# Graph attention with eight heads of 64: both masks for three source tiles in place of two

## The chip, the core and the metric

The program runs on one core of a Trainium2 chip. The metric is the device time of one execution in microseconds; lower is better. A core has TensorE (matrix products), VectorE, ScalarE, GpSimd and SyncE, each with a queue of its own that it works through in order. Engines wait for each other by semaphores.

## The reference

A graph network with 1354 nodes, 256 features and a symmetric adjacency matrix runs four layers one after another. The second one holds the graph attention with eight heads of 64 that is changed here:

```
def _gat_heads(x, adj_mask, W, a):
    Wh = jnp.einsum('nf,hfo->hno', x, W)
    src = jnp.einsum('hno,ho->hn', Wh, a[:, :O])
    dst = jnp.einsum('hno,ho->hn', Wh, a[:, O:])
    e = jax.nn.leaky_relu(src[:, :, None] + dst[:, None, :], ALPHA)
    e = jnp.where(adj_mask[None, :, :], e, NEG)
    attn = jax.nn.softmax(e, axis=-1)
    return jnp.einsum('hnm,hmo->hno', attn, Wh)
```

For a source node j and an output node i the exponential of the leaky ReLU is one product of two factors where the sum is positive and another product where it is negative. So the softmax over neighbours becomes sums over two sets of neighbours: those on the one side of the kink and those on the other. A mask of zeros and ones names each set, and TensorE multiplies masks by scaled values.

## The kernel before

The 1354 nodes are 11 tiles of 128 (NT = 11, the last one partly filled). The stage in question is `gat_wide_heads`, called once, with H = 8 heads and O = 64. It keeps values with a column of ones, so V1 = 65, and splits each value in a high and a low 16-bit half. For each head there are six blocks of 65 columns in `vv`: two (high and low) scaled by the one factor, two that are the negative of the other scaling, and two of the other scaling itself.

The output nodes stand in two chunks: chunk 0 has output tiles 0 to 5 (768 columns), chunk 1 has tiles 6 to 10 (586 valid columns). For each head and chunk:

- TensorE makes the "row" (L1042): the threshold of each output node, spread over 128 partitions, in PSUM. That of the next head is made right behind the first output tile of a chunk (`rows`).
- VectorE (`masks`, L1216) makes the mask `neg` for all 11 source tiles, one instruction each: compare the row with the source's number, multiply by the adjacency. It waits until TensorE has done the same chunk of the head before.
- ScalarE copies the row to SBUF (`copy_row`, L1170). Then `compare` (L1172 to L1181) makes, for the "flipped" source tiles alone, the opposite mask: one Relu per tile with a scale of 2 to the 40th and a bias (L1177), then one Tanh over all of them (L1180). In its program `compare(h + 1, c)` stands behind the evictions of chunk c of head h.
- GpSimd (`flip`, L1119) multiplies that by the adjacency, one instruction per flipped tile. The result is `pos`.
- For each output tile TensorE adds over the 11 source tiles t. A plain tile takes two matmuls: `neg` with four blocks (260 columns, L1063), then the adjacency `g.AT` with two blocks (130 columns, L1065), since the other set is all neighbours less `neg`. A flipped tile takes two matmuls of 130 columns: `neg` with two blocks (L1070) and `pos` with two blocks (L1072). Four PSUM banks (NB = 4) take the output tiles in turn.
- ScalarE evicts each output tile to `parts` (L1195); on that `agg_out` counts.

Per head GpSimd also runs, in this order of its program: `select(h + 2)` (L1101), `flip(h + 1, 0)`, `total(h)` (L1084, L1087, L1090: parts of head h added, scaled, written back to `val`), `scaled(h + 2)` (L1105), `flip(h + 1, 1)`, `low(h + 2)` (L1112). The three steps of `total` wait for the last eviction of head h. The last head's `total` is VectorE's. `high` (L1160) and `negate` (L1164) are ScalarE's share of `vv`; TensorE begins a head only after its `negate`. At the start ScalarE runs `high(0)`, `compare(0, 0)`, `compare(0, 1)`, `negate(0)` in this order.

`head_pairs` runs the heads; the order of the work is that of each engine's program, written out by hand, and nothing else plans it. With heads of 32 a later layer uses another function, `gat_narrow_heads`, which the change doesn't touch.

Of the kernel before, what the change touches and what calls it, by code (L numbers as in the profile page):

```python
# [15 lines left out]
NT = (N + 127) // 128  # L16
# [727 lines left out]
def gat(nc, g, tag, inT, KT, space, H, O, val):  # L744
# [11 lines left out]
    with ExitStack() as ctx:  # L756
        s = Scope(nc, ctx, tag)
        b = Graph()
        b.wa = s.sb("wa", [128, KT, 2 * H], F32)
        b.sd = s.sb("sd", [128, NT, 2 * H], F32)  # L760
        b.hj = s.sb("hj", [128, NT, H], F32)
        b.hjn = s.sb("hjn", [128, NT, H], F32)
        b.hjp = s.sb("hjp", [128, NT, H], F32)
        b.f = s.sb("f", [128, NT, 2, H], F32)
        b.ri = s.sb("ri", [128, NT, H], F32)

        b.row = s.sb("row", [128, NP], F32R)
        b.val = val
        gat_prelude(nc, g, tag + "p", inT, KT, w, ab, H, O, b)
        near = nc.values_load(g.near[0:1, 0:1], min_val=0, max_val=1)  # L770
        with nc.If(near == 1):
            if H > 1 and O < 64:
                gat_narrow_heads(nc, g, tag + "h", H, O, b, space)
            elif H > 1:
                gat_wide_heads(nc, g, tag + "h", H, O, b, space)
            else:
                gat_one_head(nc, g, tag + "h", O, b)
        with nc.Else():
            gat_rowwise(nc, g, tag + "r", inT, KT, w, H, O, b)
# [205 lines left out]
def gat_wide_heads(nc, g, tag, H, O, b, space):  # L985
# [8 lines left out]
    NB = 4  # L994
    NG = NT
    tiles_of = [range(0, 6), range(6, NT)]
    flipped = [NT - 2, NT - 1]
    F = len(flipped)
    plain = NT - F
    val, hj = b.val, b.hj  # L1000
# [1530 lines left out]
```

How the kernel before makes its waits and increments, by code:

```python
    def wait(self):  # L60
        self.eng.wait_ge(self.sem, self.n)
# [36 lines left out]
        @block.sync  # L98
        def _(sp):
            for i, (lo, hi) in enumerate(X_PIECES):
                sp.dma_start(g.x[:, lo:hi, :],
                             x_dram[lo * 128:hi * 128, :].rearrange("(t p) f -> p t f", p=128)).then_inc(x_in[i], 16)
            sp.wait_ge(cleared, 1)
            sp.dma_start(g.x[0:TAIL, NT - 1, :], x_dram[(NT - 1) * 128:N, :]).then_inc(x_in[-1], 16)
            for t in range(NT):
                k = adjacency_rows(t)
                sp.dma_start(adj.slot[t][0:k, :], adj_dram[t * 128:t * 128 + k, :]).then_inc(adj.arrived[t], 16)
# [1 line left out]
        @block.gpsimd  # L109
        def _(pool):
            fills = [(g.x[64:128, NT - 1, :], 0.0), (g.ident[:, :], 0.0), (g.ident16[:, :], 0.0)]
            for n, (region, value) in enumerate(fills):
                pool.memset(region, value).then_inc(cleared, 1)
                pool.wait_ge(cleared, n + 1)
            for m in (g.ident, g.ident16):
                pool.affine_select(out=m[:, :], in_=m[:, :], compare_op=ALU.not_equal, fill=1.0, base=0,
                                   pattern=[[-1, 128]], channel_multiplier=1).then_inc(ident_ok, 1)
            more = [(g.A[:, :, N:NP], 0.0), (g.A[64:128, NT - 1, 0:N], 0.0), (g.ones[:, :], 1.0),
                    (adj.degree[:, :], 1.0), (g.fewest[:, :], 0.0)]
            pool.wait_ge(ident_ok, 2)
            for n, (region, value) in enumerate(more):
```

## Time and profile before

| | us |
|---|---|
| median of 3 runs | 1192.67 (1192.65 to 1193.92) |
| profiled execution | 1193.63 |
| its span, first to last instruction | 1191.8 |
| the stage: first matmul to last eviction | 212.3 to 375.5 |
| granted TensorE clock, mean over the span | 0.928 |

| engine | busy us over the whole span |
|---|---|
| TensorE, matmuls | 1017.9 |
| TensorE, weight loads | 792.1 |
| VectorE | 694.6 |
| ScalarE | 451.4 |
| GpSimd | 253.2 |

Two things are to be kept apart when this is read. The shares over the whole span say little of the stage, which is 14% of it; GpSimd above all works nearly only in the two attention stages with eight heads. And a matmul's duration is longer than the distance to the next one, as they overlap in the array: what a matmul costs is the distance from start to start. In the timeline a row is one instruction or several alike in a row: start, length, engine, line, operation, output and inputs, count, and in brackets the idle time before it with what ended it.

### The profile page before, as it was taken

The page shows a single profiled execution, that of the slowest core. Times are in us where ns is not written, and L with a number is a line of the kernel's source. Part 1 is how long each engine was busy: PE and PEld are TensorE (multiplying, and loading weights), DVE is VectorE, ACT ScalarE, POOL GpSimd, SP SyncE. Part 2 cuts the span into 40 slices and gives each one's busy share as a digit, 9 for nine tenths or more (in the row PEclk, how much of TensorE's full clock was granted, in tenths as well). Part 3 has the DMA queues.
Part 4 walks back from the last instruction along what each step waited for, and adds up shares of the span by engine and source line. Part 5 has one row for each costly group of instructions (what it writes and reads, how often), then busy time and mean ns, then how long its engine had stood idle before and what let it go on. Part 6 is the DMA issues. An engine that isn't in the chain of part 4 may idle for free. (4 is left out here: it accounts for less than half of the span.)

```text
span 1191.8 us, 19356 instructions
## 1 busy us (share of the span) xinstructions
PE 1017.9 (85%) x7490; PEld 792.1 (66%) x7490; DVE 694.6 (58%) x1128; ACT 451.4 (38%) x763; POOL 253.2 (21%) x190
## 2 busy tenths in 40 slices
PE   4899974899996879979899999999999967378883
PEld 4688832799995657837468577685776845268882
DVE  4373266889894646034525446355463537699964
ACT  5641045666662521053323233332332223544532
POOL 1000002688882000020100000000000020167870
PEclk9799987899998998979799999999999988779997
DMA  7000010000000000050000000000000000000001
GB/s 295 7 1 1 1 37 0 2 1 0 0 1 29 2 0 1 1 160 1 1 1 1 1 0 0 0 0 0 0 0 1 1 18 3 0 2 1 0 2 48
DMA packets 14630, 18.40 MB, mean 15 GB/s; under 512 B 4346, under 2 KB 12434, under 8 KB 14556
## 3 DMA queue, kind: packets, MB, share of 16 engines
q1 hardware_dynamic: 14284, 17.20, 4.3%
q8 instruction: 41, 0.67, 0.2%
q14 instruction: 33, 0.27, 0.1%
q10 hardware_dynamic: 272, 0.26, 0.1%
HBM read 16.07 MB, written 1.39 MB: 15 GB/s over the span
## 5 line engine op out<-in xcount | busy, mean ns | idle before, releaser
L1216 DVE SCALAR_TENSOR_TENSOR gat8h_neg<-gat8h_row,gat_hj,g_AT 128x586 f16<-128x586 f32 (+1 forms) x176 | 146.9, 914 | 20.1 <-PE gat8h_ag L1072 15.6
L1063 PE MATMUL gat8h_ag<-gat8h_vv,gat8h_neg 128*128 128x260 f16 x792 | 146.1, 276 | 10.3 <-ACT gat8h_vv L1164 10.3
L1065 PE MATMUL gat8h_ag<-gat8h_vv,g_AT 128*128 128x130 f16 x792 | 141.2, 221 | 0.0
L2055 PE MATMUL steps_sums<-g_AT,ggnns_nm 128*128 128x512 f16 (+1 forms) x660 | 131.3, 358 | 7.5 <-DVE ggnns_nm L2280 4.8
L2082 PE MATMUL steps_gate<-steps_uv,ggnns_gw 128*128 128x512 f32 (+1 forms) x540 | 125.8, 372 | 0.0
L1434 DVE SCALAR_TENSOR_TENSOR gat3h_neg<-gat3h_row,gat_hj,g_AT 128x1354 f16<-128x1354 f32 x72 | 111.2, 1621 | 8.2 <-ACT gat3h_copied L1395 7.8
L2055 PEld LDWEIGHTS steps_sums<-g_AT,ggnns_nm 128*128 128x128 f16 x660 | 63.9, 99 | 72.2 <-DVE ggnns_nm L2280 5.9
L1307 PE MATMUL gat3h_ag<-gat3h_vv,gat3h_neg 128*128 128x132 f16 x968 | 95.3, 225 | 17.8 <-POOL gat3h_neg L1352 9.6
L2082 PEld LDWEIGHTS steps_gate<-steps_uv,ggnns_gw 128*128 128x128 f32 x540 | 95.6, 189 | 16.4
L1307 PEld LDWEIGHTS gat3h_ag<-gat3h_vv,gat3h_neg 128*128 128x128 f16 x968 | 90.8, 100 | 22.2 <-POOL gat3h_neg L1352 10.7
L1308 PE MATMUL gat3h_ag<-gat3h_vv,g_AT 128*128 128x66 f16 x968 | 94.4, 197 | 0.0
L1063 PEld LDWEIGHTS gat8h_ag<-gat8h_vv,gat8h_neg 128*128 128x128 f16 x792 | 77.6, 98 | 23.3 <-DVE gat8h_neg L1216 10.6
L1742 POOL TENSOR_TENSOR g_x<-g_x,g_m2b 128x256 f32<-128x256 f32 x11 | 7.5, 720 | 395.1 <-POOLq L47 395.1
L1308 PEld LDWEIGHTS gat3h_ag<-gat3h_vv,g_AT 128*128 128x128 f16 x968 | 90.4, 99 | 0.0
L2243 DVE SCALAR_TENSOR_TENSOR steps_gate<-ggnns_deg,ggnns_bias,steps_gate 128x512 f32<-128x512 f16 (+1 forms) x90 | 59.8, 689 | 51.7 <-PE steps_gate L2082 51.5
L2082 PE MATMUL steps_gate<-steps_st,ggnns_gw 128*128 128x512 f32 (+1 forms) x360 | 84.2, 369 | 0.0
L1065 PEld LDWEIGHTS gat8h_ag<-gat8h_vv,g_AT 128*128 128x128 f16 x792 | 77.6, 98 | 0.0
L2082 PEld LDWEIGHTS steps_gate<-steps_st,ggnns_gw 128*128 128x128 f32 x360 | 64.2, 189 | 10.9
L1195 ACT ACTIVATE gat8h_parts<-gat8h_ag 128x260 f32<-128x260 f32 x88 | 33.9, 385 | 66.3 <-PE gat8h_ag L1072 65.9
L2221 DVE SCALAR_TENSOR_TENSOR steps_uv<-steps_sums,steps_uv 128x512 fp32r<-128x512 f32 (+1 forms) x30 | 18.9, 629 | 68.8 <-ACT steps_uv L2153 67.8
L489 PE MATMUL cosl_ag<-cos_wh,cos_space 128*128 128x257 f32 x242 | 54.8, 388 | 1.8 <-DVE g_x L560 1.8
L1484 PE MATMUL gat1h_ag<-l_val,gat1h_pt 128*128 128x257 f32 x242 | 55.0, 391 | 0.7 <-DVE gat1h_pt L1502 0.7
(372 smaller groups left out, 1850.7 us busy)
## 6 DMA issues: line engine op xcount, KB each, us to landing
cos_space<-in_adj_dram SPq DMA_DIRECT2D x6, 677.0 KB, 15.9
cos_early<-in_adj_dram SPq DMA_DIRECT2D x4, 677.0 KB, 10.7
out_dram<-g_x SPq DMA_DIRECT2D x5, 256.0 KB
g_x<-in_x_dram SPq DMA_DIRECT2D x2, 512.0 KB, 5.3
l_mw<-in_L_lin_dram SPq DMA_DIRECT2D x2, 512.0 KB, 4.1
pre_wst<-in_r_WT_dram SPq DMA_DIRECT2D x1, 768.0 KB, 6.9
pre_wst<-in_z_WT_dram SPq DMA_DIRECT2D x1, 768.0 KB, 8.7
pre_wst<-in_h_WT_dram SPq DMA_DIRECT2D x1, 768.0 KB, 8.8
```

Source lines behind the costliest of these rows:

```text
L489: mm = pe.matmul(ag[r % 4][:, 0:D + 1], pt[c][:, t, off:off + 128], wh[:, t, :], start=t == 0, stop=t == NT - 1)
L1063: pe.matmul(out[:, 0:4 * V1], neg[c][:, t, off:off + 128], vv[e][:, t, 0:4, :], start=t == 0, stop=False)
L1065: pe.matmul(out[:, 2 * V1:4 * V1], g.AT[:, t, i * 128:(i + 1) * 128], vv[e][:, t, 4:6, :], start=False, stop=False)
L1195: act.activation(parts[e][:, i, :, :], ag[i % NB][:, 0:4 * V1].rearrange("p (q o) -> p q o", o=V1), ACT.Copy).then_inc(agg_out, 1)
L1216: dve.scalar_tensor_tensor(out=neg[c][:, t, 0:valid[c]], in0=line(c), scalar=hj[:, t, bass.ds(h, 1)], in1=g.AT[:, t, starts[c]:starts[c] + ...
L1307: pe.matmul(out, neg[e][:, t, off:off + 128], vv[e][:, t, 0:4, :], start=t == 0, stop=False)
L1308: mm = pe.matmul(out[:, 2 * V1:4 * V1], g.AT[:, t, off:off + 128], vv[e][:, t, 4:6, :], start=False, stop=t == NT - 1)
L1434: dve.scalar_tensor_tensor(out=neg[e][:, t, 0:N], in0=line(e), scalar=hj[:, t, bass.ds(h, 1)], in1=g.AT[:, t, 0:N], op0=ALU.is_ge, op1=ALU ...
L1484: mm = pe.matmul(ag[r % NB][:, 0:V1], pt[c][:, t, (r % 4) * 128:(r % 4 + 1) * 128], b.val[:, t, :], start=t == 0, stop=t == NT - 1)
L2055: mm = pe.matmul(sums[number[("sum", c, m)] % 2][:, 0:w], nm[p][:, t, f * 128:(f + 1) * 128], adj[:, t, a:a + w], start=t + p == 0, stop=t ...
L2082: mm = pe.matmul(out[:, 0:w], wp[:, k, col], x, start=start and n == 1, stop=stop and n == 3 * len(ks))
L2243: dve.scalar_tensor_tensor(out=gate[m][:, 0:w], in0=deg[:, side, a:a + w], scalar=bias[:, side, m:m + 1], in1=gate[m][:, 0:w], op0=ALU.mul ...
```

## The change

`flipped` gets a third member: source tiles 8, 9 and 10 in place of 9 and 10. F becomes 3 and `plain` 8; every loop over F or `plain` follows.

```
-    flipped = [NT - 2, NT - 1]
+    flipped = [NT - 3, NT - 2, NT - 1]
     F = len(flipped)
     plain = NT - F
```

In words: for each head and chunk ScalarE runs three Relus and a Tanh over three tiles, GpSimd three products, and TensorE, for each output tile, 8 plain pairs (260 + 130 columns) and 3 flipped pairs (130 + 130). VectorE's masks stay 11 per chunk. `negate` covers 8 tiles in place of 9, the two `pos` buffers grow by half, and a copy that fills a pad (L1127) covers three tiles.

## Rows read from the trace of the kernel before

**Rows 1.** One period: length; busy (count) of PE, PEld, DVE, ACT, POOL; clock; DMA
```profile
265.84:286.06 20.22, 20.22 (x249) 18.52 (x248) 18.36 (x23) 13.17 (x23) 17.23 (x11) 1.00 0.00 0
```

**Rows 2.** Waits between 225 and 350 us: total us, times, longest
```profile
DVE gat8h_neg L1216 <- PE gat8h_ag L1072: 15.6, 7, 4.4
POOL l_aw L1084 <- ACT gat8h_parts L1195: 13.8, 6, 2.8
```

**Rows 3.** Timeline of TensorE, one output tile, then a row product
```profile
282.00 0.27 PE L1063 MATMUL gat8h_ag<-gat8h_vv,gat8h_neg 128*128 128x260 f16 x1
...
283.54 0.22 PE L1070 MATMUL gat8h_ag<-gat8h_vv,gat8h_neg 128*128 128x130 f16 x1
...
283.77 0.27 PE L1063 MATMUL gat8h_ag<-gat8h_vv,gat8h_neg 128*128 128x260 f16 x1
...
287.28 0.51 PE L1042 MATMUL gat8h_row<-gat_row,gat8h_sel 128*128 128x512 f32 x2
287.63 0.29 PE L1063 MATMUL gat8h_ag<-gat8h_vv,gat8h_neg 128*128 128x260 f16 x1
```

**Rows 4.** Timeline of GpSimd, one head
```profile
289.96 3.23 POOL L1119 TENSOR_TENSOR gat8h_pos<-gat8h_pos,g_AT 128x768 f16<-128x768 f16 x2
295.39 2.75 POOL L1084 TENSOR_TENSOR l_aw<-gat8h_parts 128x1430 f32<-128x1430 f32 x1 [2.20 <-ACT gat8h_parts L1195]
...
301.84 2.63 POOL L1105 TENSOR_TENSOR g_hT<-l_val,gat_f 128x1430 f32 x1 [0.28 <-POOL l_val L1090]
304.42 2.56 POOL L1119 TENSOR_TENSOR gat8h_pos<-gat8h_pos,g_AT 128x586 f16<-128x586 f16 x2
306.93 2.95 POOL L1112 TENSOR_TENSOR gat8h_vv<-g_hT,gat8h_vv 128x1430 f16<-128x1430 f32 x1
...
310.19 3.23 POOL L1119 TENSOR_TENSOR gat8h_pos<-gat8h_pos,g_AT 128x768 f16<-128x768 f16 x2
```

**Rows 5.** Timeline of ScalarE, same head
```profile
283.97 0.39 ACT L1195 ACTIVATE gat8h_parts<-gat8h_ag 128x260 f32<-128x260 f32 x1 [1.38 <-PE gat8h_ag L1072]
...
286.02 1.75 ACT L1177 ACTIVATE gat8h_pos<-g_hT,gat_hjp 128x768 bf16<-128x768 f32 x2
287.80 1.48 ACT L1180 ACTIVATE gat8h_pos<-gat8h_pos 128x1536 f16<-128x1536 bf16 x1
...
294.92 0.39 ACT L1195 ACTIVATE gat8h_parts<-gat8h_ag 128x260 f32<-128x260 f32 x1 [1.38 <-PE gat8h_ag L1072]
295.21 1.45 ACT L1177 ACTIVATE gat8h_pos<-g_hT,gat_hjp 128x586 bf16<-128x586 f32 x2
296.69 1.18 ACT L1180 ACTIVATE gat8h_pos<-gat8h_pos 128x1172 f16<-128x1172 bf16 x1
```

**Rows 6.** Timeline of VectorE, first head and a later one
```profile
202.41 18.36 DVE L1216 SCALAR_TENSOR_TENSOR gat8h_neg<-gat8h_row,gat_hj,g_AT 128x768 f16<-128x768 f32 x22 [4.56 <-ACT g_hT L1170]
...
285.84 18.36 DVE L1216 SCALAR_TENSOR_TENSOR gat8h_neg<-gat8h_row,gat_hj,g_AT 128x768 f16<-128x768 f32 x22 [1.86 <-PE gat8h_ag L1072]
```

**Rows 7.** Timeline of ScalarE, start of stage and ends of head 0
```profile
210.89 1.16 ACT L1164 ACTIVATE gat8h_vv<-gat8h_vv 128x1170 f16<-128x1170 f16 x1
...
225.07 0.39 ACT L1195 ACTIVATE gat8h_parts<-gat8h_ag 128x260 f32<-128x260 f32 x1
...
234.25 0.39 ACT L1195 ACTIVATE gat8h_parts<-gat8h_ag 128x260 f32<-128x260 f32 x1 [1.38 <-PE gat8h_ag L1072]
```

**Rows 8.** Timeline of TensorE, first matmul of the stage
```profile
212.29 0.40 PE L1063 MATMUL gat8h_ag<-gat8h_vv,gat8h_neg 128*128 128x260 f16 x1 [10.27 <-ACT gat8h_vv L1164]
```

**Rows 9.** Stage of the narrow heads by stretch, columns as in Rows 1
```profile
1080.00:1085.00 5.00, 3.78 (x59) 3.63 (x58) 5.00 (x4) 3.08 (x3) 4.44 (x4) 0.75 0.00 0
1085.00:1090.00 5.00, 5.00 (x104) 5.00 (x102) 5.00 (x4) 1.28 (x3) 1.89 (x2) 0.91 0.00 0
...
1095.00:1100.00 5.00, 3.02 (x66) 3.02 (x67) 4.53 (x3) 3.49 (x4) 4.47 (x4) 1.00 0.00 0
```

**Rows 10.** Waits of the stage of the narrow heads
```profile
PE gat3h_ag L1307 <- POOL gat3h_neg L1352: 9.6, 7, 2.1
```

## Prediction

> **What bounds the kernel now.** I read in this order: the busy time of one period, the waits of the stage, then the timeline of each engine over the same head.
>
> The stretch of one period shows TensorE busy 20.22 of 20.22 us at full clock (granted 1.00, that is 2.4 GHz), VectorE 18.36, GpSimd 17.23 and ScalarE 13.17 [rows 1]. That busy share alone proves little, since matmul durations overlap; the distances do. One output tile takes from 282.00 to 283.77, 1.77 us, with no hole, and a row product 0.35 us more [rows 3]. Eleven tiles are 19.47 us and two row products at least 0.70, together 20.2. The period is 20.23 by GpSimd's timeline (289.96 to 310.19) [rows 4]. So in the steady heads TensorE is the bound and nothing else is.
>
> The others wait for it. VectorE waits 1.86 us per head for TensorE before its masks [rows 6], 15.6 us in 7 times with a longer first one [rows 2]. GpSimd waits 2.20 us per head for the last eviction of the head before it begins its total [rows 4], 13.8 us in 6 times [rows 2]. Two reserves are thus small: VectorE has 1.86 us in 20.23, GpSimd has 2.20. The change takes from TensorE, adds nothing to VectorE, and puts its price on ScalarE and GpSimd. So the question is whether 2.20 us will do.
>
> **Part 1, TensorE.** In a tile nine plain pairs take 282.00 to 283.54, 0.171 us each, and two flipped pairs take 283.54 to 283.77, 0.115 each [rows 3]. One pair changes sides: 0.056 us less per tile, 0.62 per head of 11 tiles, 4.9 over 88 tiles. With nothing else in the way the period would be 19.6 us. The number of matmuls and weight loads stays.
>
> **Part 2, ScalarE.** A third Relu costs 0.89 us in chunk 0 (286.02 to 287.80 for two) and 0.74 in chunk 1 (295.21 to 296.69 for two). The Tanh takes 1.48 us for 1536 columns and 1.18 for 1172, 0.82 ns a column, so 768 more cost 0.63 and 586 more cost 0.48 [rows 5]. Together 2.74 us per head on an engine that is busy 13.17 of 20.23 [rows 1], and `negate` gets 0.12 shorter (a ninth or so of 1.16 [rows 7]). In the steady heads this is hidden as work. Queued behind the longer compare are the evictions of the next chunk and `copy_row`. TensorE has four banks, all evicted when the chunk begins, and four tiles give it 6.9 us; compare 0 will take 3 x 0.89 + 2.11 = 4.8. That cover holds with 2 us to spare; were it gone, up to that much per head would show.
>
> At the start it is not hidden. TensorE's first matmul at 212.29 waits for ScalarE's `negate` [rows 8], which began at 210.89 [rows 7] behind both compares of head 0. These grow by 2.74 us and `negate` shrinks by 0.12: TensorE starts 2.6 us later. VectorE's 11 masks of chunk 0 begin at 202.41 and do not need this [rows 6]; they are there in time either way.
>
> **Part 3, GpSimd.** Per head it does 20.23 - 2.20 = 18.03 us of work, small holds included. A third product costs 1.61 us in chunk 0 (half of 3.23) and 1.26 in chunk 1 (half of 304.42 to 306.93) [rows 4]: 2.87 us. Then 18.03 + 2.87 = 20.90 us per head. That is above TensorE's new 19.6 and above the old period of 20.23. GpSimd becomes the bound, 0.67 us per head slower than now.
>
> A second way to count gives nearly the same. From the start of a head's last eviction (294.92) it is 0.47 us to the total, 9.03 us from there (295.39) to the products of chunk 1 (304.42) [rows 4, 5], and three of these end 3.8 us later. TensorE needs the third in the first tile of chunk 1. After it come the last pair (0.12), the row product (0.35), four tiles of 1.71 (6.85) and 0.20 to the eviction (283.77 to 283.97 [rows 3, 5]). The sum is 20.8 us from eviction to eviction. TensorE alone would reach that first tile's end some 1.2 us earlier, and it will stand there, for a product at L1072.
>
> **What stays.** VectorE's masks take the same 18.36 us in the first head and a later one [rows 6], and 20.9 - 18.36 leaves it 2.5 us to wait. The grown copy of the pad costs GpSimd some 0.1 us before the stage's first matmul and is off the path.
>
> A rule against giving GpSimd more is weighed here. The Trainium skill, page "GPSIMD Engine Reference", section "Key points", says that GpSimd shares its SBUF interfaces with VectorE and contends with VectorE instructions that have two SBUF inputs. The masks have one input in SBUF and one in PSUM, and the rows agree that they take no harm: 18.36 us in both heads [rows 6]. By the row the sum gets nothing for it; if the rule bit, more product time would lengthen the masks, and only beyond 2.5 us per head would the time follow.
>
> **The sum, head by head.** Before, head 0's last eviction starts at 234.25 [rows 7], those of the next six heads each 20.23 later.
> 1. Start: +2.6.
> 2. Head 0: TensorE is free to run, -0.6. Its last eviction starts at 236.2 or so (+2.0).
> 3. Head 1: chunk 0 of head 0 is done by the eviction at 225.07 [rows 7], now 225.07 + 2.6 - 0.3 = 227.4. The compare begins 0.28 later and takes 4.8, to 232.5; three products take 4.8, to 237.3. So the total begins at 237.3 and not at 236.7. Then 9.03 + 3.8 + 0.12 + 0.35 + 6.85 + 0.20 = 20.35: 257.6 for an eviction that was at 254.48. That is +3.1 so far.
> 4. Heads 2 to 6: 5 x 0.67 = 3.35, so +6.45.
> 5. Head 7 has no total and no `scaled` ahead of its products, so TensorE runs free: -0.6.
> The result is +5.8 us. Against the profiled execution's 1193.63 that is 1199.4, and its span would be 1197.6. That execution stands 0.96 above the median of the runs, 1192.67; from there it is 1198.5.
>
> **Bounds.** The lengths come from rows of this very stage and repeat from head to head, so the sum is uncertain by what lies between its two loops (20.8 or 20.9, five times: 0.5 us), by the wake-up of TensorE after a stall, and by where the clock rises in head 0. There the first matmul takes 0.40 us against 0.27 later [rows 3, 8], which is the low clock (1.2 GHz), and a tile at that level would cost up to 1.77 more; a later start could move that by 1.5 us either way. That gives 1196.5 to 1201. Below that only a rival reaches.
>
> **Rivals.**
> - The clock falls in the new stalls (slower still). TensorE now runs the steady heads at 1.00; it would stand about 1.2 us in each of six heads. In the narrow heads it waits 9.6 us in 7 times for GpSimd, up to 2.1 [rows 10]. In most of these the clock stays up, as from 1095 with TensorE busy 3.02 of 5; once it is 0.75 and then 0.91 over 10 us [rows 9]. That is 5 x 0.25 + 5 x 0.09 = 1.7 us of full speed. (0.5 is the low level, so 0.25 of a stretch missing means half of it at 1.2 GHz.) Each fall costs up to 1.7 us, as GpSimd's next total waits for TensorE's end with hardly any slack. One fall gives 1200.2, six give 1208.7. Against it: a stall comes after full activity and is shorter than the longest there. The Trainium skill, page "TensorE: Matmul & The Clock Gate", section "A second HAM failure mode: psum-queue depth-cycling", tells of frequent small idles between groups of matmuls that make the clock swing between its levels. By that rule this rival holds in full.
> - GpSimd doesn't become the bound. If two more products per head cost under 2.87 - 1.3 = 1.57 us instead of 2.87, TensorE stays the bound at 19.6: +2.6 - 8 x 0.62 = -2.4 from the start's delay and the savings, 1190.3. It decides at 2.20 us added (the reserve), where the period is the old one, and the full gain needs 1.57. All products in the timelines are alike in length, which speaks against it. The start alone costs half of TensorE's gain even here.
> - The start hides its 2.6 us as well, and TensorE stays the bound: -4.9, 1187.8. Against it stands that the first matmul waits for ScalarE by name [rows 8].
> - Two bounds at once: stalls of TensorE delay evictions and masks, which delay products further, beyond the loops counted. This would give some 1 us more per head, 1204 to 1206.
>
> **How the numbers follow.** The forecast as summed: 0.70. The clock falls at least once: 0.14. Loops that lengthen each other: 0.05. GpSimd not the bound: 0.08. That and a hidden start: 0.03. The predicted time is 1198.5. The range is 1196.5 to 1203: the forecast's own, and the clock's rival up to two or three falls. 0.2% (2.4 us, about what a measurement of this kernel can tell from no change) puts slower above 1195.1 and faster below 1190.3. Slower has the first three cases, 0.89. The fourth sits at the edge between same and faster and goes mostly to same: same 0.07, faster 0.04.
>
> **What would show it.** After the change: GpSimd's total at L1084 no longer waits for an eviction in heads 1 to 5 (13.8 us before). TensorE waits at L1072 for GpSimd's L1119, about 1.2 us in each of six heads; before there is no such wait. The distance from head to head is 20.9 us. The first matmul comes at 214.9. VectorE's wait grows to about 2.5 us per head. Wrong would be: a period of 19.6, a product under 1.2 us in chunk 0, a first matmul at 212.3, or a granted clock below 1.00 after 220 us.

## The result, and the profile after

The kernel after takes 1199.62 us (median of 5 runs, 1197.63 to 1200.54) against 1192.67 before: 1.0052 times as long, 95% interval 1.0037 to 1.0067. The change costs 7 us by the medians and 6.2 us by the ratio, whose interval is 4.4 to 8.0 us. The forecast was 1198.5, in a range from 1196.5 to 1203.

The profiled execution of the kernel after took 1200.54 us, with a span of 1198.8 us at a mean clock of 0.926. Two periods, columns as in [rows 1]:

```profile
275.43:296.29 20.86, 19.90 (x249) 18.04 (x247) 18.34 (x23) 15.51 (x24) 20.05 (x14) 1.00 0.00 0
296.29:317.16 20.87, 19.90 (x249) 18.04 (x247) 18.37 (x23) 15.51 (x24) 20.05 (x13) 1.00 0.00 0
```

One head takes 20.87 us. GpSimd is busy 20.05 of it, and the rest of its time is the small holds between the steps of `total`. TensorE is no longer full, 19.90. ScalarE went from 13.17 to 15.51, VectorE stays at 18.36. The clock is at 1.00 here and in every stretch from 222 to 384 us. The waits between 225 and 362 us show the same (total us, times, longest):

```profile
DVE gat8h_neg L1216 <- PE gat8h_ag L1072: 21.3, 8, 7.1
...
PEld gat8h_ag L1070 <- POOL gat8h_pos L1119: 6.1, 6, 1.1
PE gat8h_ag L1070 <- POOL gat8h_pos L1119: 6.1, 7, 1.0
POOL gat8h_pos L1119 <- ACT gat8h_pos L1180: 1.7, 1, 1.7
```

GpSimd's wait for an eviction ahead of its total, 13.8 us in [rows 2], is not among them. A wait of TensorE for GpSimd's product has taken its place, up to 1.0 us each. GpSimd's single wait of 1.7 us for the Tanh is in head 0, where item 3 of the forecast's sum has it. VectorE waits 2.5 us per head, as forecast. GpSimd's timeline over one head answers to [rows 4]:

```profile
296.29 4.83 POOL L1119 TENSOR_TENSOR gat8h_pos<-gat8h_pos,g_AT 128x768 f16<-128x768 f16 x3
301.11 2.76 POOL L1084 TENSOR_TENSOR l_aw<-gat8h_parts 128x1430 f32<-128x1430 f32 x1
...
307.56 2.62 POOL L1105 TENSOR_TENSOR g_hT<-l_val,gat_f 128x1430 f32 x1 [0.28 <-POOL l_val L1090]
310.14 3.81 POOL L1119 TENSOR_TENSOR gat8h_pos<-gat8h_pos,g_AT 128x586 f16<-128x586 f16 x3
...
317.16 4.83 POOL L1119 TENSOR_TENSOR gat8h_pos<-gat8h_pos,g_AT 128x768 f16<-128x768 f16 x3
```

The products stand there three by three, 4.83 and 3.81 us long, and `total` at 301.11 starts with no idle time. TensorE at the first tile of chunk 1 of one head:

```profile
291.67 0.22 PE L1070 MATMUL gat8h_ag<-gat8h_vv,gat8h_neg 128*128 128x130 f16 x1
...
291.88 0.23 PE L1070 MATMUL gat8h_ag<-gat8h_vv,gat8h_neg 128*128 128x130 f16 x1
...
293.13 0.23 PE L1070 MATMUL gat8h_ag<-gat8h_vv,gat8h_neg 128*128 128x130 f16 x1 [0.96 <-POOL gat8h_pos L1119]
293.20 0.22 PE L1072 MATMUL gat8h_ag<-gat8h_vv,gat8h_pos 128*128 128x130 f16 x1
293.24 0.50 PE L1042 MATMUL gat8h_row<-gat_row,gat8h_sel 128*128 128x512 f32 x2
```

The first product is there when TensorE comes to it. The second costs it 0.1 us (its pair starts 0.21 us behind the first, where 0.115 is usual). For the third, which GpSimd ends at 293.08, it waits 0.96 us; then come the last pair and the row product. From start to start the three pairs take 1.23 us more than pairs without a wait would, and 1.2 was forecast. The wait is booked at L1070, the first matmul of the pair, since the semaphore is waited for ahead of both.

The start of the stage answers to [rows 7]: ScalarE's compares of head 0, `negate`, and the first two evictions.

```profile
206.04 2.56 ACT L1177 ACTIVATE gat8h_pos<-g_hT,gat_hjp 128x768 bf16<-128x768 f32 x3
208.63 2.12 ACT L1180 ACTIVATE gat8h_pos<-gat8h_pos 128x2304 f16<-128x2304 bf16 x1
210.66 2.12 ACT L1177 ACTIVATE gat8h_pos<-g_hT,gat_hjp 128x586 bf16<-128x586 f32 x3
212.81 1.67 ACT L1180 ACTIVATE gat8h_pos<-gat8h_pos 128x1758 f16<-128x1758 bf16 x1
214.39 1.06 ACT L1164 ACTIVATE gat8h_vv<-gat8h_vv 128x1040 f16<-128x1040 f16 x1
219.15 0.39 ACT L1195 ACTIVATE gat8h_parts<-gat8h_ag 128x260 f32<-128x260 f32 x1 [3.70 <-PE gat8h_ag L1072]
...
221.76 0.39 ACT L1195 ACTIVATE gat8h_parts<-gat8h_ag 128x260 f32<-128x260 f32 x1 [1.05 <-PE gat8h_ag L1072]
```

Three Relus and a Tanh over three tiles stand there twice ahead of `negate`. The first matmul comes at 215.68. What ran ahead of the stage was 0.84 us later in this execution (first row product at 201.36, not 200.52), so the delay is 2.55.

The granted clock of the same stretch, before and then after (it is the last but two of the columns; 0.50 is the low level, 1.2 GHz):

```profile
214.00:216.00 2.00, 2.00 (x15) 1.58 (x14) 2.00 (x4) 0.21 (x1) 2.00 (x3) 0.61 0.00 0
```

```profile
218.00:220.00 2.00, 2.00 (x14) 1.56 (x12) 2.00 (x3) 0.49 (x2) 2.00 (x3) 0.50 0.00 0
220.00:222.00 2.00, 2.00 (x27) 1.86 (x26) 1.60 (x3) 0.94 (x2) 2.00 (x2) 0.99 0.03 8
```

Before, the first matmul comes at 212.29 and the clock rises between 214 and 216; after, it comes at 215.68 and the clock is low until 220.

It is best to count from the stage's first row product (L1042) to the start of its last eviction (L1195), since the rest of the program varies by itself. That is 174.54 us before and 180.87 after, +6.33. By heads, in us added to the start of a head's last eviction: head 0 +2.43, head 1 +3.59, head 6 +6.95, head 7 +6.33.

### The profile page after: what moved, and what is told of

It reads as the page before. It is cut to its first block and busy times, and to the rows that moved or that the text cites. A ratio compares the mean times of both kernels' runs of the same rounds, so it can differ in the third digit from the quotient of the medians.

```text
span 1198.8 us, 19410 instructions
## 1 busy us (share of the span) xinstructions
PE 1019.1 (85%) x7490; PEld 793.4 (66%) x7490; DVE 694.9 (58%) x1128; ACT 470.3 (39%) x779; POOL 275.8 (23%) x206
## 5 line engine op out<-in xcount | busy, mean ns | idle before, releaser
L1063 PE MATMUL gat8h_ag<-gat8h_vv,gat8h_neg 128*128 128x260 f16 x704 | 131.0, 276 | 12.8 <-ACT gat8h_vv L1164 12.8
L1065 PE MATMUL gat8h_ag<-gat8h_vv,g_AT 128*128 128x130 f16 x704 | 126.2, 221 | 0.0
L1063 PEld LDWEIGHTS gat8h_ag<-gat8h_vv,gat8h_neg 128*128 128x128 f16 x704 | 68.9, 98 | 24.7 <-DVE gat8h_neg L1216 13.2
L1119 POOL TENSOR_TENSOR gat8h_pos<-gat8h_pos,g_AT 128x768 f16<-128x768 f16 (+1 forms) x48 | 69.1, 1466 | 3.1 <-ACT gat8h_pos L1180 3.1
L1065 PEld LDWEIGHTS gat8h_ag<-gat8h_vv,g_AT 128*128 128x128 f16 x704 | 69.1, 98 | 0.0
L822 POOL MEMSET gat_row<- 128x1408 f32 x3 | 3.8, 1272 | 226.8 <-POOLq L47 226.8
```

The costliest lines, as they stand in the source:

```text
L1063: pe.matmul(out[:, 0:4 * V1], neg[c][:, t, off:off + 128], vv[e][:, t, 0:4, :], start=t == 0, stop=False)
L1065: pe.matmul(out[:, 2 * V1:4 * V1], g.AT[:, t, i * 128:(i + 1) * 128], vv[e][:, t, 4:6, :], start=False, stop=False)
L1119: pool.tensor_tensor(pos[c][:, n, 0:valid[c]], pos[c][:, n, 0:valid[c]], g.AT[:, plain + n, starts[c]:starts[c] + valid[c]], ALU.mult).the ...
```

## Experiments

The stage is counted as just said. The period is that of heads 2 to 5. "Behind" is from the start of the last eviction to the end of the span; stage, period and "behind" are those of one profiled execution. The ratio is to the kernel before on the same chip, with its 95% interval.

| kernel | stage | period | behind | time, ratio |
|---|---|---|---|---|
| before | 174.54 | 20.22 | 816.7 | 1192.67 |
| after | 180.87 | 20.87 | 816.6 | 1.0052 (1.0037 to 1.0067) |
| product only | 180.06 | 21.10 | 815.9 | 1.0041 (1.0027 to 1.0055) |
| ScalarE only | 177.67 | 20.22 | 816.5 | 1.0023 (1.0014 to 1.0032) |
| no third product | 173.96 | 19.84 | 817.4 | 1.0000 (0.9991 to 1.0010) |
| one flipped tile | 176.85 | 20.85 | 817.1 | 1.0042 (1.0026 to 1.0058) |
| three, early negate | 179.39 | 20.87 | 818.0 | 1.0028 (1.0018 to 1.0039) |
| two, early negate | 171.90 | 20.22 | 819.2 | 1.0004 (0.9995 to 1.0013) |
| three in chunk 0 only | 176.62 | 20.30 | 817.4 | 1.0024 (1.0014 to 1.0033) |
| same, early negate | 173.94 | 20.30 | 817.0 | 0.9991 (0.9982 to 1.0000) |
| same, a Tanh per tile | 171.27 | 19.88 | 822.3 | 0.9980 (0.9969 to 0.9990) |
| before again | 174.56 | 20.22 | 819.7 | one run, 1196.33 |
| after again | 180.96 | 20.87 | 816.3 | one run, 1200.66 |
| two, early negate again | 173.10 | 20.22 | 818.0 | one run, 1192.69 |

**GpSimd's product alone**, in the kernel before:

```
             def flip(h, c):
                 pool.wait_ge(steep_ok, C * h + c + 1)
+                pool.tensor_tensor(spare[c][:, 0:valid[c]], g.AT[:, plain - 1, starts[c]:starts[c] + valid[c]],
+                                   g.AT[:, plain, starts[c]:starts[c] + valid[c]], ALU.mult).then_inc(spare_ok, 1)
                 for n in range(F):
```

> The kernel before with one more product of GpSimd per head and chunk, of the same size and ahead of the real two, whose result nobody reads; ScalarE and TensorE as before. Theory (GpSimd's load per head sets the period): GpSimd has 20.90 us of work per head, and from one head's last eviction over total, scaled and three products to the next one it is 0.47 + 9.03 + 3.8 + 0.12 + 0.35 + 4 x 1.77 + 0.20 = 21.05 us against 20.23, in six heads: +4.9, so 1197.6. Rival (ScalarE's longer compare is what costs): 1192.7, as ScalarE does no more.

By the ratio this is 4.9 us slower, as expected, and the period is 21.10 against 21.05. In its GpSimd timeline nothing else is changed:

```profile
287.22 1.30 POOL L1119 TENSOR_TENSOR gat8h_spare<-g_AT 128x586 f16<-128x586 f16 x1
288.48 2.54 POOL L1122 TENSOR_TENSOR gat8h_pos<-gat8h_pos,g_AT 128x586 f16<-128x586 f16 x2
...
294.23 1.63 POOL L1119 TENSOR_TENSOR gat8h_spare<-g_AT 128x768 f16<-128x768 f16 x1
295.83 3.23 POOL L1122 TENSOR_TENSOR gat8h_pos<-gat8h_pos,g_AT 128x768 f16<-128x768 f16 x2
299.28 2.76 POOL L1085 TENSOR_TENSOR l_aw<-gat8h_parts 128x1430 f32<-128x1430 f32 x1 [0.22 <-ACT gat8h_parts L1198]
```

The rival, which put the cost on ScalarE and forecast no change, falls. Here the loop from eviction to eviction closes and not GpSimd's own sum: `total` at 299.28 still waits 0.22 us for an eviction.

**ScalarE's share alone**, in the kernel before (GpSimd's and TensorE's indices into `pos` are moved by one):

```
+    R = 3
...
-                for n in range(F):
+                for n in range(R):
                     act.activation(pos[c][:, n, 0:valid[c]].bitcast(BF16), copied[c], ACT.Relu,
```

> The kernel before, but ScalarE makes the third Relu and the Tanh over three tiles; the third tile's result is neither multiplied nor read, GpSimd and TensorE do what they did. Theory (GpSimd sets the period, ScalarE costs only at the start): the first matmul comes 2.7 us later, the period stays 20.23: 1195.4. Rival (ScalarE's compare delays evictions and products in every head): the full loss of the change and TensorE's gain on top, 1199.6 or more.

By the ratio this is 2.7 us slower, as the theory has it, and the period is that of before to 0.01 us. So in the kernel with two products the longer compare costs at the start only. The stage grew by 3.1: 2.66 is the later first matmul, and 0.4 came with the second output tile, where the clock rises later.

**The change without GpSimd's third product:**

```
-                for n in range(F):
+                for n in range(1, F):
                     pool.tensor_tensor(pos[c][:, n, 0:valid[c]], pos[c][:, n, 0:valid[c]],
```

> The kernel after, without GpSimd's product for source tile 8 (that tile's second mask stays unmultiplied by the adjacency, which leaves out part of the mask); TensorE waits for the Tanh there instead. Theory: GpSimd is back at 18.03 us per head, TensorE becomes the bound at 19.6 to 19.7 us: start +2.6, eight heads -0.62 each, so -2.4 and 1190.3. Rival (ScalarE): 1199 as after. Rival (VectorE's masks come late once TensorE is faster): a period above 19.8 and 1192 or more.

The time is that of before, 6 us less than after. The product was the cause of the long period. But the period is 19.84, not 19.6, and the gain of 2.4 us is not there. This is what the third expectation named: VectorE's masks. Its timeline and TensorE's at the same place, the first tile of chunk 0:

```profile
286.70 18.35 DVE L1219 SCALAR_TENSOR_TENSOR gat8h_neg<-gat8h_row,gat_hj,g_AT 128x768 f16<-128x768 f32 x22 [1.48 <-PE gat8h_ag L1075]
306.54 13.94 DVE L1219 SCALAR_TENSOR_TENSOR gat8h_neg<-gat8h_row,gat_hj,g_AT 128x768 f16<-128x768 f32 x16 [1.49 <-PE gat8h_ag L1075]
```

```profile
296.80 0.22 PE L1073 MATMUL gat8h_ag<-gat8h_vv,gat8h_neg 128*128 128x130 f16 x1
...
297.10 0.23 PE L1073 MATMUL gat8h_ag<-gat8h_vv,gat8h_neg 128*128 128x130 f16 x1
...
297.23 0.59 PE L1042 MATMUL gat8h_row<-gat_row,gat8h_sel 128*128 128x512 f32 x2
297.66 0.28 PE L1063 MATMUL gat8h_ag<-gat8h_vv,gat8h_neg 128*128 128x260 f16 x1
```

The 11 masks of chunk 0 take 10.2 us from 286.70, to 296.9, and TensorE's last pair comes at 297.10, 0.30 us behind the one before where 0.12 is usual. Then come the row product (0.43) and five tiles (8.6), and 0.3 us later VectorE may begin again at 306.54. That loop, 10.2 + 0.2 + 0.1 + 0.4 + 8.6 + 0.3 = 19.8 us, is longer than TensorE's own 19.6. A faster pair shortens only the five tiles in it. VectorE is busy 18.36, yet waits 1.48 in each round of a loop that it helps to set. This is read from the trace; no run changed the masks to test it.

**One flipped tile:**

```
-    flipped = [NT - 3, NT - 2, NT - 1]
+    flipped = [NT - 1]
```

> The same list one shorter than before: only tile 10 gets both masks. Theory: TensorE stays the bound with 20.23 + 0.62 = 20.85 us per head, the start comes 2.7 us earlier: 8 x 0.62 - 2.7 = +2.3, so 1195.0, with two as the best of one, two and three. Rival (each flipped tile costs more on the side engines than it gives TensorE at any number): faster than before, 1186 or so.

Stage and period are as expected (+2.31 us, 20.85), so TensorE is the bound there as before, and a flipped tile gives it 0.62 us per head in this direction too. The time missed: +5.0 us with an interval of 1.9 to either side, where +2.3 was expected. Its six runs fell in two groups, two near 1196 with a mean clock of 0.927 and 0.929, four near 1200 with 0.924 to 0.926. The profile is one of the lower group. What made the upper group is open.

**Three flipped tiles, `negate` of head 0 ahead of the second compare:**

```
             high(0, 0)
-            for c in range(C):
-                compare(0, c)
+            compare(0, 0)
             negate(0, 0)
+            compare(0, 1)
```

> The kernel after, with ScalarE's negate of head 0 moved ahead of the compare of chunk 1. Theory (2.6 us of the loss come from TensorE's late start behind both compares, the rest from GpSimd's period): the first matmul comes 3.8 us earlier, but its first tile then ends with GpSimd's third product of chunk 0, so some 3 us are won: ratio to before 1.0027, 1196 to 1197; the period stays 20.87. Rival (the start is hidden, GpSimd's chain would have delayed head 0 anyway): 1199.6 as after.

By the ratio this is 3.3 us slower than the kernel before, where the change as such is 6.2, so some 3 us came from that order, as expected. This is uncertain by 2 us or so, as the two ratios are from two chips. The profiled execution, the slowest of this kernel's eight (1201.21 us), shows more and less than that:

```profile
216.79 0.39 ACT L1195 ACTIVATE gat8h_parts<-gat8h_ag 128x260 f32<-128x260 f32 x1 [0.71 <-PE gat8h_ag L1072]
...
220.81 0.39 ACT L1195 ACTIVATE gat8h_parts<-gat8h_ag 128x260 f32<-128x260 f32 x1 [2.46 <-PE gat8h_ag L1072]
```

From its first row product the first tile is evicted 3.0 us earlier than in the kernel after, as expected. The second follows 4.02 us later, against 2.61 after and 2.20 in the kernel before. Granted clock in stretches of 2 us of the same execution:

```profile
218.00:220.00 2.00, 2.00 (x15) 1.60 (x14) 2.00 (x4) 0.35 (x1) 2.00 (x2) 0.50 0.04 8
220.00:222.00 2.00, 2.00 (x23) 1.84 (x21) 2.00 (x4) 0.39 (x1) 2.00 (x3) 0.77 0.00 0
```

TensorE is still at its low level (0.50, 1.2 GHz) until past 220, while it had matmuls since 212.60, with one wait of 0.55 us in the first tile, which ends at 216.36, right behind GpSimd's third product (216.30), as expected. So in this execution half of what the order wins was given back by the clock. Whether that belongs to this order or to this execution is not shown; the next kernel's two executions differ in the same place.

**The same order with two flipped tiles.** The edit is the one above, in the kernel before.

> The kernel before with the same move at the start. Theory: TensorE starts at 209.5 in place of 212.3, its first tile ends with VectorE's last mask near 212.8 in place of 215.6: -2.7, so 1190.0. Rival (the clock rises no earlier, so the early start is given back): within 1 us of before.

Both theories are half right. The stage is 2.64 us shorter in the first profile. The time isn't: 1.0004, and the interval leaves at most 0.6 us of gain. One more execution each of the kernel before, the one after and this one:

> The kernel before once more, unchanged, for its profile: how far the stretches ahead of and behind the stage differ between executions of the same code. Theory (they differ by 1 to 2 us with the clock's rises and falls, and the stage itself repeats): from first row product to last eviction 174.5 us again, the stretch behind it somewhere between 815 and 819. Rival (the stretch behind repeats to 0.2 us and follows the change): 816.7 again.

> The kernel after once more, unchanged, for the same reason. Theory: 180.9 us from first row product to last eviction again, the rest differs by 1 to 2 us. Rival: the rest repeats, 816.6.

> The kernel before with the early negate once more: its stage was 2.6 us shorter, yet its time was that of before. Theory (the shorter stage puts the later layers at other points of the clock's rises and falls, where they lose it again): 171.9 us in the stage, and behind it 818 to 819 again. Rival (chance of one execution): behind it 816 to 817.

The stage repeats to 0.02 us before and to 0.09 after; in the early-negate kernel it is 1.2 longer the second time, 1.0 of it in the second output tile, as above. There the first matmul comes at 211.54 in one execution and at 208.99 in the other, and the clock rises between 214 and 216 in both (0.89 and 0.83 in that stretch). What lies behind doesn't repeat. It was 816.7 and 819.7 in two executions of the kernel before:

```profile
375.06:1191.80 816.74, 693.28 (x4778) 521.92 (x4778) 448.93 (x681) 273.62 (x453) 114.56 (x92) 0.93 0.03 10
```

```profile
374.79:1194.50 819.71, 696.15 (x4778) 524.28 (x4778) 448.92 (x681) 273.44 (x453) 114.44 (x92) 0.92 0.03 10
```

VectorE, ScalarE and GpSimd did the same work to 0.2 us, TensorE was busy 2.9 us longer at a lower mean clock (0.92 against 0.93). In the kernel after it was 816.6 and 816.3, as its rival had it, in the early-negate kernel 819.2 and 818.0. What lies ahead of the stage varies too: its first row product comes at 202.34 and 199.79 in the early-negate kernel, at 200.52 and 200.23 in the kernel before. Two executions are too few to say that an early end of the stage makes the later layers slower. But the mean clock over the span was 0.9255 on average over the 11 runs of the early-negate kernel and 0.9276 over the 30 of the kernel before beside them. That the gain didn't reach the time is measured, and it went with a lower clock; why the clock was lower is open.

**Three flipped tiles in chunk 0 alone**, since GpSimd's reserve of 2.20 us would cover one product of 1.61:

```
+    few = [0, 1]
...
-                            if t < plain:
+                            if t < plain + few[c]:
...
-                for n in range(F):
+                for n in range(few[c], F):
                     pool.tensor_tensor(pos[c][:, n, 0:valid[c]], pos[c][:, n, 0:valid[c]],
```

> Three flipped tiles in chunk 0 and two in chunk 1. Theory: GpSimd has 18.03 + 1.61 = 19.64 us per head, TensorE 20.23 - 6 x 0.056 = 19.89, so TensorE stays the bound and wins 0.34 x 8 = 2.7; the start costs 0.89 + 0.63 = 1.5: -1.2, so 1191.5. Rival (any third product hurts): a period of 20.3 or more and 1194 or more.

It missed, and the rival came: the period is 20.30 and not 19.89, and by the ratio the kernel is 2.9 us slower than before, not 1.2 faster. GpSimd and ScalarE over one head:

```profile
284.21 2.63 POOL L1106 TENSOR_TENSOR g_hT<-l_val,gat_f 128x1430 f32 x1 [0.28 <-POOL l_val L1091]
...
293.27 4.84 POOL L1120 TENSOR_TENSOR gat8h_pos<-gat8h_pos,g_AT 128x768 f16<-128x768 f16 x3 [0.68 <-ACT gat8h_pos L1181]
298.06 2.77 POOL L1085 TENSOR_TENSOR l_aw<-gat8h_parts 128x1430 f32<-128x1430 f32 x1
...
304.52 2.63 POOL L1106 TENSOR_TENSOR g_hT<-l_val,gat_f 128x1430 f32 x1 [0.28 <-POOL l_val L1091]
```

```profile
286.88 1.42 ACT L1161 ACTIVATE gat8h_vv<-g_hT 128x1430 f16<-128x1430 f32 x1 [0.65 <-POOL g_hT L1106]
...
288.46 2.57 ACT L1178 ACTIVATE gat8h_pos<-g_hT,gat_hjp 128x768 bf16<-128x768 f32 x3
291.07 2.12 ACT L1181 ACTIVATE gat8h_pos<-gat8h_pos 128x2304 f16<-128x2304 bf16 x1
```

This is another loop. GpSimd's `scaled` begins at 284.21 and ends at 286.8. ScalarE's `high` waits for it (0.65 us) and holds an eviction behind it. Then come the eviction, three Relus, the Tanh, to 293.2. GpSimd waits 0.68 us for that, does three products, `total` at 298.06, and `scaled` again at 304.52, 20.31 us later. ScalarE's compare of chunk 0, 4.7 us, is fully on this path. In the kernel after the loop is there too, 0.6 us shorter than the 20.87 of GpSimd's sum: its Tanh ends at 295.67, and GpSimd comes to the products at 296.29.

```profile
293.55 2.12 ACT L1180 ACTIVATE gat8h_pos<-gat8h_pos 128x2304 f16<-128x2304 bf16 x1
```

**The same with the early negate:**

> The kernel with three flipped tiles in chunk 0 alone and the early negate together. Theory: the first tile ends with GpSimd's third product, 0.7 us earlier than before, and the period is 19.89: -2.7 - 0.7 = -3.4, so 1189.3. Rival (period not shortened): 1192.

The period is 20.30 again, so the rival came. The ratio 0.9991 is 1.1 us less than before, with an interval that reaches from 2.1 us less to no change; 3.4 less was expected.

**A Tanh per tile.** If that loop is right, the product must not wait for the whole compare:

```
                for k, n in enumerate(todo):
                    act.activation(pos[c][:, n, 0:valid[c]].bitcast(BF16), copied[c], ACT.Relu,
                                   bias=b.hjp[:, plain + n, bass.ds(h, 1)], scale=-STEEP).then_inc(above_ok, 1)
                    if k:
                        steep(k - 1)
                steep(len(todo) - 1)
```

Here `steep(k)` is the Tanh of one tile, and `flip` waits for one more Tanh ahead of each product.

> Three flipped tiles in chunk 0, two in chunk 1 and the early negate as in the run before it, but ScalarE runs one Tanh per tile right behind the next Relu, and GpSimd's product waits for its own tile's Tanh. That run had a period of 20.30 us where TensorE's 19.89 was expected. Theory (a loop closed over scaled, high, an eviction, the whole compare of chunk 0, three products, total and back to scaled, 20.3 us): the first product can begin some 2 us earlier, the loop falls to 18.3 and TensorE's 19.9 is the bound: six or seven heads x 0.4 won, so the stage is 2.5 us shorter than with one Tanh. Rival (the period of 20.30 was set by something else, such as evictions waiting behind ScalarE's work, which now gets longer): a period of 20.3 or more.

```profile
287.46 4.85 POOL L1120 TENSOR_TENSOR gat8h_pos<-gat8h_pos,g_AT 128x768 f16<-128x768 f16 x3
292.56 2.76 POOL L1085 TENSOR_TENSOR l_aw<-gat8h_parts 128x1430 f32<-128x1430 f32 x1 [0.25 <-ACT gat8h_parts L1205]
```

```profile
283.37 1.75 ACT L1187 ACTIVATE gat8h_pos<-g_hT,gat_hjp 128x768 bf16<-128x768 f32 x2
285.02 0.83 ACT L1183 ACTIVATE gat8h_pos<-gat8h_pos 128x768 f16<-128x768 bf16 x1
285.76 0.92 ACT L1187 ACTIVATE gat8h_pos<-g_hT,gat_hjp 128x768 bf16<-128x768 f32 x1
286.58 1.56 ACT L1183 ACTIVATE gat8h_pos<-gat8h_pos 128x768 f16<-128x768 bf16 x2
```

The first Tanh ends at 285.9. The products begin at 287.46 right behind GpSimd's own queue and `total` waits for an eviction again. The period fell from 20.30 to 19.88, the stage by 2.67 us, as expected; TensorE is busy 40.00 of the 40 us from 265 to 305. This version is the only one shown to be faster than the kernel before: 0.9980 (0.9969 to 0.9990), 2.4 us less, for the three edits together. What the Tanh per tile alone gives the time is not shown, as this interval and that of the run before it overlap.

## Why the prediction was right, and where a term was off

**The bound moves to GpSimd.** Right, and shown from both sides: the product alone makes a long period, and leaving it out takes it away. 20.90 us per head were forecast from the rows of before, 20.87 came, with no wait of GpSimd for another engine in it. Heads 2 to 6 were to add 3.35 us and added 3.36.

**TensorE's saving.** Right as a saving (the last head is 0.62 us shorter), wrong as the floor. "With nothing else in the way the period would be 19.6 us" left out VectorE's loop, which closes at 19.84. It didn't touch the sum, as GpSimd was above it, but it made the rival with a TensorE bound too cheap: 1190.3 was its price, and the kernel that has no third product took as long as before.

**The start.** The first matmul was to come 2.6 us later and came 2.55 later. Item 2 of the sum put head 0 at +2.0, and it is +2.43. This is the term that was mis-sized. TensorE's clock rose later behind its first matmul, as the stretches above show: the second tile is evicted 2.61 us behind the first, not 2.20. The same distance is 2.66, 2.58 and 2.51 in the other executions where `negate` stands behind two three-tile compares (after again, ScalarE only, no third product), and 2.20 to 2.26 in the three with the start of before. The uncertainty was named among the bounds, the value taken for it was zero. Item 3 adds 1.1 and got 1.16, item 5 takes 0.6 and got 0.62.

**ScalarE hidden in the steady heads.** It was in this kernel, but the reason given isn't the one that counts. The text looked at evictions and banks ("2 us to spare"). The tight place is the loop over `scaled`, `high` and the compare, with 0.6 us to spare, and it broke where GpSimd had less to do.

**The sum.** +5.8 forecast for the stage, +6.33 measured, 0.43 of the rest in head 0. By the runs the change is +6.95, and what is over the stage's share is inside the ratio's interval. How near 1199.62 is to 1198.5 says little: the forecast stands on a median of 1192.67, and the kernel before had medians of 1193.73, 1194.02 and 1194.56 in the three later sets of 17 to 30 runs. The terms of the stage are the better test.

**The rivals.** The clock did not fall in the new stalls: it is 1.00 from 222 to 384 us, in all six heads that have them. GpSimd's products did not become cheaper, 4.83 us for three against 3.23 for two. The start did not hide. Stalls that lengthen each other would have shown as a period above 20.9. The stalls are booked as 1.0 us each, 6.1 in all, at L1070 and not at L1072; counted from start to start they are the 1.2 us expected.

**GpSimd beside VectorE.** With GpSimd busy 20.05 of 20.87 us the masks still take 18.36 us per head. That agrees with the statement of the Trainium skill, "GPSIMD Engine Reference", "Key points", which names VectorE instructions in a 2-port mode or with two SBUF inputs: of the masks' two tensors one is in SBUF. What masks with both in SBUF would take, no run here shows.

## What to carry to other kernels

Where one engine is full and the others wait for it, what an edit may add to another engine is that engine's wait per round; here it was 2.20 us and the edit added 2.87. That is a limit and not a promise: a kernel that added only 1.61 had a longer period too, by 0.08 us, through a loop over ScalarE. The busy share doesn't show this, nor the loops that run through several engines. Add up each loop once around (who waits for whom until the same instruction comes again), the one through an engine that seems half idle too. And look at the first round by itself: work that is hidden later may stand ahead of the first matmul.

## What the runs showed of the hardware that was not expected

- Two executions of the same program differed by 3.0 us in the 817 us behind the stage, with equal work on three engines and a lower mean clock of TensorE. Ahead of the stage, where all these kernels are alike, its first row product came between 199.67 and 202.34 us. A gain of 1.4 to 2.6 us in one stage could be seen in the profiles and not in the time.
- An earlier first matmul was not always an earlier full clock. The early-negate kernel with two flipped tiles began its matmuls at 211.54 us in one execution and at 208.99 in another, and the granted clock was 0.50 until 214 and 0.83 to 0.89 from 214 to 216 in both. In the kernel with three flipped tiles and the early negate the first matmul came at 212.60, and the clock was 0.50 until 220.
